# Places and slots for the down weights of a transformer layer in its first three tiles

### Which function is being tuned?

```
def _weight_quant(w):
    scale = 1.0 / clip(mean(abs(w)), 1e-05)
    return clip(round(w * scale), -1.0, 1.0) / scale
def _act_quant(x):
    scale = 127.0 / clip(max(abs(x), axis=-1), 1e-05)
    return clip(round(x * scale), -128.0, 127.0) / scale
def _bitlinear(x, w):
    return einsum('bsi,oi->bso', _act_quant(x), _weight_quant(w))

x = x + softmax(causal(Q @ K.T / sqrt(128))) @ V @ Wo      # Q, K, V from layernorm(x)
n = layernorm(x)
x = x + _bitlinear(silu(_bitlinear(n, w_gate)) * _bitlinear(n, w_up), w_down)   # 1024 -> 4096 -> 1024
```

### What was edited?

T1 becomes two more places for down pieces, T1a and T1b; which up pieces lie in which place, the slots of the sums and of the rounding, and which of every four down pieces VectorE scales alone are changed with it. From iteration 0 on `weights` stands at the head of each chunk slot, ahead of the SiLU. The transposes of tile 1's h, whose target is `pt_p`, go from chunk slots of iteration 2 to slots d2 and d3 and behind them.

```diff
-UP_ORDER = [3, 11, 14, 2, 6, 10, 15, 5, 7, 12, 13, 4, 8, 9, 0, 1]
+UP_ORDER = [4, 10, 14, 3, 7, 11, 15, 2, 6, 12, 13, 5, 9, 8, 0, 1]
...
-DOWN_SUM_AT = [("S4a", "S4b", "S5a", "S5b", "T2a", "T2b", "S6a", "S6b", "S7a", "S7b")[q % 10] for q in range(32)]
+HALVES = ("S4a", "S4b", "S5a", "S5b", "T1a", "T1b", "T2a", "T2b", "S6a", "S6b", "S7a", "S7b")
+DOWN_SUM_AT = [HALVES[q % 12] for q in range(32)]
...
-        cand = [s for s in ("T2a", "T2b", "S7b", "S7a", "S6b", "S6a", "S5b", "S5a")
-                if s not in regions or (q < 4 * regions[s] and q % 4 != 3)]
+        cand = [s for s in ("T1a", "T1b", "T2a", "T2b", "S7b", "S7a", "S6b", "S6a", "S5b", "S5a")
+                if s not in regions or (q < 4 * regions[s] and q % 4 != 1)]
...
-    for p, k in zip(range(2, 16), (0, 0, 0, 0, 1, 1, 2, 2, 3, 3, 4, 4, 5, 5)):
+    for p, k in zip(range(2, 16), (0, 0, 0, 0, 1, 1, 2, 2, 3, 3, 4, 4, 5, 6)):
         put(0, "c%d" % k, ("uq", p))
-    for it, n in ((0, (0, 0, 0, 0, 1, 2, 2, 2, 1, 1, 1, 1)), (1, (2, 2, 3, 2, 2, 3, 2, 2, 3))):
+    for it, n in ((0, (0, 0, 0, 0, 0, 1, 1, 2, 1, 2, 2, 1)), (1, (2, 2, 3, 3, 3, 3, 3, 3))):
...
-    for it, n in ((1, (0, 0, 0, 0, 0, 0, 0, 0, 0, 1, 1, 1)), (2, (2, 2, 2, 3, 2, 2, 2, 3, 3, 4, 4))):
+    for it, n in ((1, (0, 0, 0, 0, 0, 0, 0, 0, 0, 2, 2, 2)), (2, (2, 2, 3, 3, 3, 3, 3, 3, 2, 2))):
...
-    return i % 2 == 0 if kind[1] == "a" else i % 4 != 3
+    return i % 2 == 0 if kind[1] == "a" else i % 4 != 1
...
-           2: (("c2", "c3"), ("c3", "c4"), ("c6", "c7"), ("c7", "c7"))}
+           2: (("d2", "d2"), ("d3", "d3"))}
...
+                    if it == 2 and c >= 2:
+                        h_transpose(1, c - 2)
...
-            for j in down_of(it)[1:]:
-                for q in range(4):
-                    down(j, q)
+            if it == 2:
+                h_transpose(1, 2)
+                down(1, 0)
+                down(1, 1)
+                h_transpose(1, 3)
+                down(1, 2)
+                down(1, 3)
                 downs += 1
...
+                if it >= 0 and s[0] == "c":
+                    weights(it, s)
...
                 if s[0] == "c" and c >= 1 and has_f:
                     silu(ft, c - 1)
...
-                weights(it, s)
+                if it < 0 or s[0] == "d":
+                    weights(it, s)
```

More of the change, by code:

```diff
@@ L28 @@
 SLOTS = ("c0", "c1", "c2", "c3", "c4", "c5", "c6", "c7", "d0", "d1", "d2", "d3")
-UP_ORDER = [3, 11, 14, 2, 6, 10, 15, 5, 7, 12, 13, 4, 8, 9, 0, 1]
+UP_ORDER = [4, 10, 14, 3, 7, 11, 15, 2, 6, 12, 13, 5, 9, 8, 0, 1]
 GATE_AT = ["S0", "S1", "S2", "S3", "G1", "S4", "S5", "S6", "G2", "S7", "S8", "S9", "G3", "S10", "S11", "T1"]
-UP_AT = {3: "T0", 11: "T2", 14: "S0", 2: "S1", 6: "S2", 10: "S3", 15: "S0", 5: "S4", 7: "S5", 12: "S6", 13: "S7",
-         4: "S8", 8: "S9", 9: "T1", 0: "S10", 1: "S11"}
+UP_AT = {4: "T0", 10: "T2", 14: "S0", 3: "S1", 7: "S2", 11: "S3", 15: "S0", 2: "S4", 6: "S5", 12: "S6", 13: "S7",
+         5: "S8", 9: "S9", 8: "T1", 0: "S10", 1: "S11"}
 UP_AGAIN = {14: "S10", 15: "S11"}
@@ L132 @@
 TR = {}
-H_BEHIND = {(1, "o"): (0,), (1, "qk"): (1, 2), (1, "x"): (3,), (2, "l"): (0, 1), (2, "qk"): (2, 3)}
+H_BEHIND = {(1, "o"): (0,), (1, "qk"): (1, 2), (1, "x"): (3,), (2, "x"): (0, 1, 2, 3)}
 for _it in range(-2, 3):
@@ L186 @@
             + ["w" + s for s in ["G0", "G1", "G2", "G3"] + ["S%d" % i for i in range(12)] + ["T0", "T1", "T2"]]
-            + ["w" + s for s in ["T2a", "T2b"] + ["S%d%s" % (i, h) for i in (4, 5, 6, 7) for h in "ab"]])
+            + ["w" + s for s in ["T1a", "T1b", "T2a", "T2b"] + ["S%d%s" % (i, h) for i in (4, 5, 6, 7) for h in "ab"]])
 ENG_SEMS = ["wacast", "ones", "bn", "rs", "ln1", "qkv", "qev", "s", "mx", "exp", "negm", "wx", "av", "oc", "wo", "x1add",
@@ L313, in place @@
             return kv[:, 2048:6144].bitcast(F32)
+        if s in ("T1a", "T1b"):
+            o = 0 if s == "T1a" else 2048
+            return pt_p[:, o:o + 2048].bitcast(F32)
         if s in ("T2a", "T2b"):
@@ L439, in h_transpose @@
             e.wait_ge(sem["hb"], 2 * t + b // 2 + 1)
+            if t == 1:
+                e.wait_ge(sem["exp"], CB[5])
             for k in range(8 * b, 8 * b + 8):
@@ L469, in scores @@
                     e.wait_ge(sem["exp"], CB[t])
-                if t == 4:
-                    e.wait_ge(sem["ptev"], len(TR))
             elif b == 3:
@@ L595, in tensor_prog @@
                 if s[0] == "c" and it in H_SLOTS:
-                    for b in range(4):
+                    for b in range(len(H_SLOTS[it])):
                         if H_SLOTS[it][b][0] == s:
@@ L788, in vector_prog @@
                 if s == "c7" and it in H_SLOTS:
-                    for b in range(4):
+                    for b in range(len(H_SLOTS[it])):
                         if H_SLOTS[it][b][1] == s:
                             evacuate(("h%d" % b, it - 1), [(hqT(it - 1)[:, 1024 * b:1024 * (b + 1)], trb)])
+                if at_slot("xb", it, s) and s == "c7" and has_a:
+                    x_to_bf16(at)
                 if s[0] == "c" and c >= 1 and has_f:
@@ L821, in vector_prog @@
                     block_max(qt, c)
-                if at_slot("xb", it, s) and has_a:
+                if at_slot("xb", it, s) and s[0] == "d" and has_a:
                     x_to_bf16(at)
@@ L837, in vector_prog @@
                 output(0)
+                for b in (2, 3):
+                    evacuate(("h%d" % b, 1), [(hqT(1)[:, 1024 * b:1024 * (b + 1)], trb)])
                 for j in range(16, NT):
@@ L944, in weight_scaled @@
             if kind == "uq" and i >= 4:
-                e.wait_ge(sem["scaled"], scaled_count[("uq", i // 4 * 4 - 2)])
+                e.wait_ge(sem["scaled"], scaled_count[("uq", i // 4 * 4 - 1)])
             if kind == "dq" and i >= 8 and i % 4 == 0:
@@ L964, in scalar_prog @@
                 c = int(s[1])
+                if it >= 0 and s[0] == "c":
+                    weights(it, s)
+                if at_slot("xq", it, s) and s == "c7" and has_a:
+                    x_round(at)
                 if s[0] == "c" and c >= 1 and has_f:
@@ L976, in scalar_prog @@
                     exp_block(qt, 0)
-                if at_slot("xq", it, s) and has_a:
+                if at_slot("xq", it, s) and s[0] == "d" and has_a:
                     x_round(at)
@@ L1095, in load_pred @@
                 return UP_AGAIN_PRED[i]
-            if kind == "da" and i < 10:
-                return ("uq", {"S4": 5, "S5": 7, "T2": 11, "S6": 12, "S7": 13}[DOWN_SUM_AT[i][:2]])
+            if kind == "da" and i < 12:
+                return ("uq", {"S4": 2, "S5": 6, "T1": 8, "T2": 10, "S6": 12, "S7": 13}[DOWN_SUM_AT[i][:2]])
             return before[(kind, i)]
@@ L1127, in x_reload @@
             if t in (1, 2):
-                e.wait_ge(sem["wq"], 16 + 4)
+                e.wait_ge(sem["wq"], 16 + 5)
             elif t == 3:
```

### What does the profiler show before the change?

One profiled execution on the slowest core, in us unless ns is written; L12 is line 12 of the kernel. 1 busy time (PEld: TensorE's weight loads), 2 busy tenths in 40 slices (PEclk: granted clock), 3 DMA queues, 4 the chain that ended last, 5 costly groups with the idle time before them and its releaser, 6 DMA issues.

```text
span 1674.0 us, 23463 instructions; the slowest of 8 cores (1664.6 to 1674.0 us)
## 1 busy us (share of the span) xinstructions
PE 1481.4 (88%) x7350; PEld 695.4 (42%) x7350; DVE 850.5 (51%) x1299; ACT 733.8 (44%) x854; POOL 162.0 (10%) x486
## 2 busy tenths in 40 slices
PE   2006677599999999999999999999999999999997
PEld 1003333244444444444444444444444444444443
DVE  4577767244444444444445554544555555555431
ACT  3567565233344344444444434444444444344421
POOL 0000111001001111111111110001111111100000
PEclk9999889699999999999999999999999999999999
DMA  9996867423333333433343333444444343334312
GB/s 301 308 307 184 266 191 220 138 56 81 84 85 86 87 87 88 88 83 74 76 91 77 78 82 84 95 96 97 98 96 84 78 88 80 86 76 90 83 44 51
DMA packets 294856, 190.09 MB, mean 114 GB/s; under 512 B 269264, under 2 KB 269264, under 8 KB 290128
## 3 DMA queue, kind: packets, MB, share of 16 engines
q1 hardware_dynamic: 294736, 188.60, 44.5%
HBM read 105.45 MB, written 17.30 MB: 73 GB/s over the span
## 4 chain that ended last, share of the span: by engine, by line
PE 82%; DMA 5%; DVE 4%; issue 3%; ACT 2%; SPq 2%; DVEq 1%; POOL 0%; ACTq 0%; POOLq 0%
PE pb L547 25%; PE pb L530 25%; PE pb L532 25%; PE pb L455 2%; DMA pt_p<-wg 2%; SPq L1119 2%; PE pb L500 2%; PE pb L482 2%; DMA sraw<-wu 2%; DMA kv<-wd 1%; PE pb L561 1%; DVE small L741 1%; DVE h_sb L715 1%; ACT wg8x L948 1%; ACT wd L948 1%
## 5 line engine op out<-in xcount | busy, mean ns | idle before, releaser
L530 PE MATMUL pb<-wg8x,xqT_sb 128*128 128x512 fp8e4 x2048 | 780.8, 381 | 14.9 <-DVE h_sb L715 7.5
L532 PE MATMUL pb<-wu,xqT_sb 128*128 128x512 fp8e4 x2048 | 780.4, 381 | 0.0
L547 PE MATMUL pb<-wd,hqT_a 128*128 128x512 fp8e4 x1920 | 433.2, 383 | 24.0 <-DVE wd L767 24.0
L715 DVE SCALAR_TENSOR_TENSOR h_sb<-pb,small,g_sb 128x512 f32<-128x512 f32 x256 | 192.1, 750 | 425.1 <-ACT g_sb L916 425.0
L916 ACT ACTIVATE g_sb<-pb,small 128x512 f32<-128x512 f32 x256 | 175.9, 687 | 470.5 <-PE pb L532 468.1
L530 PEld LDWEIGHTS pb<-wg8x,xqT_sb 128*128 128x128 bf16 x2048 | 201.3, 98 | 253.5 <-issue 23.2
L532 PEld LDWEIGHTS pb<-wu,xqT_sb 128*128 128x128 bf16 x2048 | 201.2, 98 | 234.6 <-issue 4.6
L547 PEld LDWEIGHTS pb<-wd,hqT_a 128*128 128x128 bf16 x1920 | 188.1, 99 | 248.9 <-issue 32.9
L718 DVE TENSOR_REDUCE small<-h_sb 128x1 f32<-128x512 f32 x256 | 175.6, 686 | 27.9 <-DVE h_sb L715 1.4
L925 ACT ACTIVATE hq<-h_sb,small 128x2048 int16<-128x2048 f32 x64 | 127.4, 1992 | 4.7 <-POOL small L1049 4.7
L736 DVE SCALAR_TENSOR_TENSOR x_sb<-pb,small,x_sb 128x1024 f32<-128x1024 f32 x30 | 38.5, 1284 | 147.0 <-PE pb L547 147.0
(11 more groups left out here) (125 smaller groups left out, 1038.4 us busy)
## 6 DMA issues: line engine op xcount, KB each, us to landing
x_sb<-x SPq DMA_DIRECT2D x64, 512.0 KB, 4.5
sraw<-wd SPq DMA_DIRECT2D x41, 512.0 KB, 6.8
sraw<-wu SPq DMA_DIRECT2D x15, 1024.0 KB, 10.4
y<-x_sb SPq DMA_DIRECT2D x30, 512.0 KB, 3.6
sraw<-wg SPq DMA_DIRECT2D x12, 1024.0 KB, 29.2
kv<-wd SPq DMA_DIRECT2D x23, 512.0 KB, 5.2
wg8x<-wg SPq DMA_DIRECT2D x3, 1024.0 KB, 31.0
pt_p<-wa SPq DMA_DIRECT2D x1, 1024.0 KB, 8.6
```

The lines of the kernel that those rows point to most:

```text
L530: e.matmul(pb[n % 2][:, 0:512], xqT[t % 2][:, k * 128:(k + 1) * 128], wg8x[:, w0:w0 + 512], start=(k == 0), stop=(k == 7))
L532: inst = e.matmul(pb[n % 2][:, 512:1024], xqT[t % 2][:, k * 128:(k + 1) * 128], wu8[:, w0:w0 + 512], start=(k == 0), stop=(k == 7))
L547: inst = e.matmul(pb[2][:, half * 512:(half + 1) * 512], hqT(j)[:, k * 128:(k + 1) * 128], wd8[:, k * D + half * 512: k * D + (half + 1) * ...
L715: e.scalar_tensor_tensor(hc, pb[n % 2][:, 512:1024], c1u[t % 2], g_s[n % 2], ALU.mult, ALU.mult).then_inc(sem["st"], 1)
```

### What were the times without the change?

| | |
|---|---|
| time, median of 3 runs | 1676.17 us (1675.28 to 1727.09) |
| profiled execution, its own time | 1675.52 us |
| its span on the slowest core | 1674.0 us (cores 1664.6 to 1674.0) |
| busy, TensorE matmul | 1481.4 us, 88% |
| busy, VectorE | 850.5 us, 51% |
| busy, ScalarE | 733.8 us, 44% |
| DMA, mean over the span | 114 GB/s |

### What was expected?

It took TensorE's idle time in tiles 0 to 2, above all round trips through T2's halves, as the bound; 12, 6 and 2 us gained less 2 us lost gave about 18 us, so 1658 us, range 1638 to 1676 us.

### What happened to the run time?

The kernel now needs 1.4% less time.

| | before | after |
|---|---|---|
| time, median | 1675.72 us (4 runs) | 1651.87 us (4 runs) |
| ratio to before, 95% interval | | 0.9857 (0.9834 to 0.9879) |
| profiled execution, its own time | 1675.52 us | 1652.57 us |
| its span on the slowest core | 1674.0 us | 1651.0 us |
| TensorE matmul, busy | 1481.4 us | 1477.3 us |

A forecast was written before the change was run, and what follows sets the result against it.

The forecast's parts named there:

- the round trips through the two halves of T2: End of tile 2: last down pieces have only these to land in, so TensorE's matmuls wait 24.0 us for rounded pieces.
- The round trips about halved, 12 us less: End of tile 2: four places for late pieces were to about halve 25 us of round trips, 12 us less.
- Six us from earlier slots that no longer wait for a place: Tiles 0 to 2, while weights are summed and rounded: earlier slots no longer waiting for a place, 6 us less.
- Two us from the low clock: Matmuls that ran at the low clock before the change were forecast to give 2 us less.
- two us lost by the h transposes: Tile 1's four h transposes, now between the matmuls of tile 2's end, were to cost 2 us in all.
- The way to a slower kernel, SiLU behind pieces that have not landed, 28 us: SiLU holds up gate and up matmuls in all 24 chunk slots, 1.16 us each: 28 us against 18 gained, 1686 us.

### Why was the prediction right, and where a term was off?

**The measured outcome and its main cause.** The kernel went from 1675.72 to 1651.87 us because the last rounded piece of the down weights is ready 22.0 us earlier (310.7 to 288.7 us, median of eight cores), and the end of tile 2's matmuls on the down weights follows it at a nearly fixed distance, 23.1 to 24.2 us in the eight kernels that were measured. It is earlier because the last pieces no longer go in turn through the two halves of one place, T2. Before, the last seven of the 32 pieces alternated between these halves, and four of them lay in the same one. Their four round trips, of which the first began at 289.82 us, followed each other up to the matmuls at 314.86 us: 25.04 us, 6.3 us each.

```profile
297.55 3.29 DMA kv<-wd
...
302.53 4.78 DMA kv<-wd
...
309.42 3.68 DMA kv<-wd
...
314.02 0.70 DVE wd L767
```

In each, the load waits until the piece before it in that half has been rounded, then lands, then is scaled and rounded. Two things of the change shorten this chain, and each was measured (these kernels have copies for the DMA transposes). With two more places alone, added to the kernel before with its h transposes moved, the time fell from 1671.7 to 1658.78 us, 12.9 us. With everything of the change but those places for the rounding (the loads for the sums still used them) it was 1657.95 us, 13.8 us under the same 1671.7 us. Both together gave 1650.17 us, 21.5 us under it. So neither is the larger part in itself: whichever comes first gives about 13 us, and the other 8 to 9 us on top.

**What bounds the kernel: right.** The prediction named the round trips through the two halves of T2 at the end of tile 2. They were the bound: with the h transposes moved and no new place they stood in the chain four times, and TensorE waited 24.8 us.

The Trainium skill says the like in "Perfetto Trace Analysis", section "Optimization Strategy": a gap that repeats on the engine that should be busy can mean that there is not enough on-chip memory (SBUF or PSUM) for the next tile. The trace agrees: with two more places alone TensorE's wait for rounded pieces went from 24.8 to 15.2 us.

**The round trips about halved, 12 us less: the mechanism right, the term too small for the whole change.** Two more places alone brought the last rounding 11.3 us forward (309.5 to 298.2 us) and the time 12.9 us down, so the term fits the places by themselves. That is partly luck, as the halving was not counted out. But the change also leaves four pieces behind the chunk slots and not eleven (six in tile 1 and 22 in tile 2's chunk slots, for 3 and 18), and with four places those four had been loaded ahead. No round trip was left. With the pieces' late slots put back, places kept, one round trip came back and 5.1 us were lost. The step that was off is that the 25 us were taken as halved, where places and earlier slots together took all of them; the last rounding came 22.0 us earlier.

**Six us from earlier slots that no longer wait for a place: not where they were looked for.** The prediction put them in the slots of tiles 1 and 2 themselves. Tile 2's gate and up matmuls do not end earlier but 2.0 us later (275.0 us for 273.0): its chunk slots hold four pieces more, and TensorE waits 12.4 us there for h, for 2.9 us before. The slots paid at the end of the tile. With the new places already in the kernel before, the new slots of the sums, the up weights' places, VectorE's pieces and the order brought the total of the sums 4.2 us earlier, the last rounding 5.1 us earlier and the time 3.5 us down; the earlier slots of the rounding then gave 5.1 us. Together that is 8.6 us for the 6. Of these only the order was measured by itself: with the whole change but the order, the total came 2.4 us later and the last rounding 2.1 us.

**Two us from the low clock, and two us lost by the h transposes: they nearly cancel.** On the slowest cores the 16 matmuls behind the last rounding took 6.58 us before, after a wait of 17.31 us, and 3.61 us in the changed kernel, so the clock (granted at 0.51 and at 1.00 there) gave 3.0 us. Over the eight cores it is less, 6.0 us for 5.2 (medians). The stretch from the last rounding to the end shrank by 1.8 us on the slowest cores and by 1.1 us in the median, so on the slowest cores the transposes between the matmuls took back at most some 1.2 us. Moving the transposes alone let the first down matmul start 2.4 us earlier, and the time went down to 1671.7 us and not up (the copies had a part in that, 1.7 us between the change with and without them).

**The way to a slower kernel, SiLU behind pieces that have not landed, 28 us: real, but a third of that.** The wait for h grew by 9.5 us on the slowest cores. It did not reach the end: with the pieces' late slots put back the gate and up matmuls ended 5.2 us earlier and the kernel 5.1 us later. With the weights' work put back behind the SiLU the wait for h was 6.1 us, but 5.7 us of waiting for pieces came instead of 1.7, and the time was 1.7 and 3.8 us longer in two executions. That pieces rounded during the wait for h are the ones that the down matmuls would have waited for fits both, and was not shown piece by piece.

**The sum.** 18 us were forecast and 23.9 measured; the range (1638 to 1676 us) held it. By single runs with the copies, to about 1 us each, the 26.2 us from the kernel before (1676.38 us, median beside those runs) to the whole change (1650.17 us) are 4.7 us for the moved transposes and the copies, for terms of 2 and 2 us that were forecast to cancel; 12.9 us for the places, for 12; and 8.6 us for the slots and the order, for 6. Taken in the other order the slots and the order give 13.8 us and the places 7.8 us, so that single terms came near their forecasts hangs on the order in which they are taken.

### What carries over to other kernels?

Where a chain shows the same place being loaded, used and loaded again, count the round trips behind the point at which the consumer stands ready: their number times the time of one is the wait (four times 6.3 us here, for a wait of 24.0 us). The number is that of the late pieces that share one place, so more places and pieces that are used before that point both lower it. Two remedies for one chain do not add up: here they gave 12.9 and 13.8 us each and 21.5 us together, so measure one with the other in place. Waits ahead of that point (here the growth from 2.9 to 12.4 us in the chunk slots) are no loss as long as the last piece, and not the slots, sets the end.

### What did the runs show of the hardware?

A 512 KB load on the chain behind 280 us took 3.13 to 6.26 us from issue to landing in the kernels here; before the change the DMA engines were 0.60 busy from 297 to 314 us. In the changed kernel a load on the chain at 261 us, with the DMA 0.99 busy from 250 to 270 us, took 10.70 us. The spread of the late loads, 3.13 us, is larger than the two engine steps that follow one (1.16 and 0.70 us), so such a chain cannot be timed to better than a few us from one trip.

The Trainium skill, "DMA: Bandwidth & Descriptors", section "Anatomy of one DMA — SWDGE (gpsimd) path", gives 2.0 us and the bytes over 436 GB/s for one transfer on another path than these loads take; as an estimate that is 3.2 us for 512 KB. The shortest late landing here, 3.13 us, agrees, and the longest of them is twice that.

TensorE's clock was at the half level (1.2 of 2.4 GHz) behind its long wait. Windows of the kernel before, the wait and the 16 matmuls behind it:

```profile
297.00:314.00 17.00, 0.55 (x3) 0.06 (x1) 5.46 (x8) 7.49 (x6) 0.00 (x0) 0.60 0.60 192
315.00:321.00 6.00, 6.00 (x15) 2.12 (x14) 0.00 (x0) 0.00 (x0) 0.00 (x0) 0.51 0.00 0
```

And of the changed kernel, the same matmuls behind a wait of 1.74 us:

```profile
294.00:297.50 3.50, 3.50 (x17) 1.61 (x18) 0.45 (x1) 1.24 (x1) 0.81 (x3) 1.00 0.42 144
```

The granted clock is 0.51 and 1.00: the 16 matmuls of 512 columns took 6.58 us behind 17.31 us of idle time, and 3.61 us behind 1.74 us. On five of the eight cores of the changed kernel, behind waits of 3.4 to 5.4 us, they took 5.0 to 5.3 us at a clock of 0.68 to 0.71; on another core, behind 3.4 us, 3.61 us at 1.00. The first window also shows that in the last three round trips all parts had time to spare: the DMA 0.60 busy, ScalarE 7.49 and VectorE 5.46 of 17 us.

The Trainium skill, "TensorE: Matmul & The Clock Gate", section "Wait — 56ns, not 53.3ns?", has 426.7 and 215.7 ns between the starts of matmuls of 512 columns at the two levels; the trace agrees: in the middle of the sixteen one starts 427 ns after the other before, and 216 ns after the other in the changed kernel.
